# Three unused tiles that shift the start addresses of a matmul-bound kernel's operands

## The chip, the cores and the metric

The kernel runs on the eight cores of one Trainium2 chip. Each core computes 256 of the 2,048 rows with a full copy of the weights; the cores exchange nothing. The metric is the device time of the slowest core in microseconds (us). Engines are named as in the profile: PE (matmuls), PEld (PE's weight loads), DVE, ACT, POOL, and SP, which here only issues transfers.

## The reference

```python
def reference(...):
    x = L0_attn_hidden_states                      # (2, 1024, 512)
    xn = layernorm(x)                              # over the last axis
    # branch s
    approx_up = xn @ up_w.T                        # S = 128
    delta = xn @ gate_w.T - local_point
    approx_out = approx_up @ local_approx_output.T
    for idx in range(6):
        m = idx + 1
        dterm = exp(log(abs(delta)) * m - discount_factor[idx])
        if m % 2 == 1: dterm = dterm * sign(delta)
        tmp = dterm * approx_up
        if m > 4: tmp = tmp * (abs(delta) <= 2.5)
        approx_out = approx_out + tmp @ fuse_weight[:, :, idx].T
    s = approx_out + (silu(xn @ ffn_gate_w.T) * (xn @ ffn_up_w.T)) @ ffn_down_w.T      # F = 1248
    # branch g: weights are integers -1, 0, 1 with a scale for each row
    g = silu((silu(xn @ gate_w2.T) * (xn @ up_w2.T)) @ down_w2.T)                      # F = 1792
    return x + s * g
```

## The kernel before

Work is laid out by hand, engine by engine, with semaphores between them. SBUF tiles are allocated one behind the other in the order of the `sb(...)` calls, and that order alone sets their addresses.

A core normalises its 256 rows (DVE, ACT, POOL), turns them over on PE and holds them as `[128, 4, 256]`: four slices of H = 512 by 256 rows. The result is kept in parts, so that products keep single precision: `xhi` and `xlo` in fp32r, a high part and what is left over, and `xhi16` and `xlo16` in f16.

The two feed-forward networks are cut into 24 units of 128 hidden columns, 14 of the integer network (A) and 10 of the float network (B), in the order of the table ORDER. A unit has three steps on PE:

- gate and up (`gate_up`, `times` at L552, `some` at L557): the weights' 128 x 128 pieces are loaded, and a part of x moves through, 256 columns. A unit of A takes 16 such matmuls in f16 (`wint` with `xhi16` and `xlo16`), a unit of B 24 in fp32r (`whi` with `xhi` and `xlo`, `wlo` with `xhi`).
- silu and product: ACT (L338) and DVE (L488) make `h32`, ACT rounds it to the high part (L345), DVE subtracts for the low part (L502): `hhi16`, `hlo16` for A, `hhi`, `hlo` for B.
- down (`down`, L644), two units later: a part of h is loaded, 128 x 128, and the down weights move through, 512 columns. A unit of A takes 4 matmuls, one of B 6, into banks of the tile `turned`.

In names such as `gate<-xhi,wint` of a matmul the first name behind the arrow is the operand that moves, and the second is the one that was loaded.

Weights come by SP's queue into `raw`, whole units of 768 KB behind the first three; ACT and DVE turn them into `wint` and `wdown` (A) or `whi` and `wlo` (B). The first products of x with the local weights (`lhi`, `llo`) and the first unit of B are interleaved (`local_and_first`). DVE makes the seven Taylor terms `thi`, `tlo` between the units, from `up` and `delta`. After the last unit PE adds the Taylor products (`taylor`, L652: terms loaded, `fhi` and `flo` moving, 512 columns, at the very end 256) and the last down step (`last_down`, L660); DVE multiplies by g, adds x, and SP writes the result from `xn`.

Of the kernel before, what the change touches and what calls it, by code (L numbers as in the profile page):

```python
# [6 lines left out]
P = 128  # L7
F32 = mybir.dt.float32
# [58 lines left out]
def build(nc, x, wA, wB, wlocal, wfuse, vec, dscale, out):  # L67
    with ExitStack() as ctx:
        def sb(name, shape, dt):
            return ctx.enter_context(nc.sbuf_tensor(name, shape, dt))  # L70
# [7 lines left out]
        xrow = sb("xrow", [P, RT, H], F32)  # L78
        xn = sb("xn", [P, RT, H], F32)
        res = xn  # L80
        xhi = sb("xhi", [P, KT, ROWS], F32R)
        xlo = sb("xlo", [P, KT, ROWS], F32R)
        xhi16 = sb("xhi16", [P, KT, ROWS], F16)
# [7 lines left out]
        ident = sb("ident", [P, P], F32)  # L91
        idle = sb("idle", [P, ROWS], F16)

        raw = sb("raw", [P, RAW, CHUNK], F32)
        wint = sb("wint", [P, INTS, 2 * CW], F16)
        wdown = sb("wdown", [P, WD, CW], F16)
# [18 lines left out]
        unscale = sb("unscale", [P, 1], F32)  # L115
        shrink = sb("shrink", [P, 1], F32)

        sg = sb("sg", [P, 2, ROWS], F32)
        h32 = sb("h32", [P, 2, ROWS], F32)
        hhi = sb("hhi", [P, HB, ROWS], F32R)  # L120
# [619 lines left out]
```

## Time and profile before

| what | value |
|---|---|
| median of the runs | 105.53 us (lowest 105.2 us) |
| profiled execution, its own time | 106.41 us |
| its span on the slowest core (core 2) | 104.6 us |
| spans of the eight cores | 103.2 to 104.6 us |
| PE busy | 99.2 us (95%) |
| DVE busy | 73.4 us (70%) |
| ACT busy | 53.1 us (51%) |
| HBM read, written | 22.04 MB, 0.52 MB |

The span runs from the first to the last instruction on a core; the time of an execution lies 1.8 us above it here. A matmul's end is modelled in the profile, so durations of single matmuls overlap; a start is recorded. The chain of work that ended last follows the last instruction back, at each step to what released it, or to the one before it on its engine, and its pieces don't overlap.

### The profile page before, as it was taken

Reading aid. Unit: us, or ns where it says so; the run is one execution under the profiler, and the core shown is the slowest. Engines: PE = TensorE matmul, PEld = TensorE weight load, DVE = VectorE, ACT = ScalarE, POOL = GpSimd, SP = SyncE. Lnnn points to the kernel's source line nnn. Section 1 sums busy time; section 2 is a strip of 40 time slices with the busy share of each in tenths; the row PEclk is TensorE's granted clock in tenths of the full one; section 3 lists DMA queues with packets and bytes.
Section 4 is the critical chain, followed back from the end, with each engine's and each line's share of the span. In section 5 each row is a group of like instructions: output and inputs, shape, how many; then the busy total and the mean of one; then the engine's idle time right before and its main releaser. Section 6 shows DMA issues by size and latency. Waiting matters only on the chain.

```text
span 104.6 us, 1898 instructions; the slowest of 8 cores (103.2 to 104.6 us)
## 1 busy us (share of the span) xinstructions
PE 99.2 (95%) x690; PEld 82.6 (79%) x690; DVE 73.4 (70%) x160; ACT 53.1 (51%) x114; POOL 6.0 (6%) x16
## 2 busy tenths in 40 slices
PE   5987999999999999999999999999999999999980
PEld 4765989978977887897789788789777788688870
DVE  0586959959896995995596975397677896602471
ACT  5184776178239547843765663556456734330000
POOL 2075430000000000000000000000000000000000
PEclk9999999999999999999999999999999999999999
DMA  3969999999999999999999999998300000000202
GB/s 44 210 146 289 285 317 280 330 317 341 339 291 299 336 310 333 328 336 301 314 332 319 305 325 294 354 323 298 143 20 0 9 0 0 0 0 0 100 5 95
DMA packets 6344, 22.67 MB, mean 217 GB/s; under 512 B 832, under 2 KB 1344, under 8 KB 6336
## 3 DMA queue, kind: packets, MB, share of 16 engines
q1 hardware_dynamic: 6336, 22.57, 68.7%
q8 instruction: 5, 0.08, 0.3%
q14 instruction: 3, 0.02, 0.1%
HBM read 22.04 MB, written 0.52 MB: 216 GB/s over the span
## 4 chain that ended last, share of the span: by engine, by line
PE 83%; DMA 9%; SPq 3%; DVE 1%; issue 1%; ACT 1%; DVEq 0%
PE gate L552 24%; PE up L552 24%; PE turned L644 24%; DMA raw<-in_wB 9%; PE turned L652 7%; PE gate L652 2%; SPq L228 1%; SPq L230 1%; SPq L226 1%; PE gate L660 1%; DVE wlo L395 1%; PE turned L660 1%; ACT whi L306 1%; DVE h L527 0%; SPq L234 0%
## 5 line engine op out<-in xcount | busy, mean ns | idle before, releaser
L345 ACT ACTIVATE hhi<-h 128x256 f16<-128x256 f32 (+1 forms) x24 | 10.0, 416 | 26.2 <-DVE h L488 26.2
L395 DVE TENSOR_TENSOR wlo<-raw,whi 128x512 fp32r<-128x512 f32 x30 | 19.7, 687 | 3.4 <-ACT whi L306 3.0
L306 ACT ACTIVATE whi<-raw 128x512 fp32r<-128x512 f32 x30 | 17.7, 619 | 2.2 <-DMA raw<-in_wB 2.2
L488 DVE SCALAR_TENSOR_TENSOR h<-up,vecs,sg 128x256 f32<-128x256 f32 x14 | 6.7, 481 | 6.9 <-PE up L552 6.1
L502 DVE TENSOR_TENSOR hlo<-h,hhi 128x256 f16<-128x256 f32 (+1 forms) x24 | 10.1, 419 | 1.0 <-ACT hhi L345 1.0
L644 PE MATMUL turned<-wdown,hhi 128*128 128x512 f16 x28 | 10.7, 381 | 0.0
L644 PE MATMUL turned<-wdown,hlo 128*128 128x512 f16 x28 | 10.6, 379 | 0.0
L403 DVE TENSOR_SCALAR wint<-raw 128x1024 f16<-128x1024 int32 x14 | 9.6, 683 | 0.0
L299 ACT ACTIVATE wdown<-raw 128x512 f16<-128x512 int32 x14 | 8.6, 615 | 0.0
L552 PE MATMUL gate<-xhi,wint 128*128 128x256 f16 x56 | 8.4, 273 | 0.0
L552 PE MATMUL gate<-xlo,wint 128*128 128x256 f16 x56 | 8.4, 273 | 0.0
L552 PE MATMUL up<-xhi,wint 128*128 128x256 f16 x56 | 8.4, 273 | 0.0
L552 PE MATMUL up<-xlo,wint 128*128 128x256 f16 x56 | 8.4, 273 | 0.0
L552 PEld LDWEIGHTS gate<-xhi,wint 128*128 128x128 f16 x56 | 5.2, 98 | 3.8 <-issue 1.1
L338 ACT ACTIVATE sg<-gate,vecs 128x256 f32<-128x256 f32 x14 | 6.5, 462 | 2.5 <-PE gate L552 2.5
L644 PE MATMUL turned<-whi,hhi 128*128 128x512 f32 x18 | 7.6, 425 | 0.0
L644 PE MATMUL turned<-whi,hlo 128*128 128x512 f32 x18 | 7.1, 396 | 0.0
L644 PE MATMUL turned<-wlo,hhi 128*128 128x512 f32 x18 | 7.1, 394 | 0.0
L552 PE MATMUL gate<-xhi,whi 128*128 128x256 f32 x40 | 6.9, 293 | 0.2 <-DVE wlo L395 0.2
L552 PEld LDWEIGHTS gate<-xhi,whi 128*128 128x128 f32 x40 | 5.9, 188 | 1.2 <-issue 0.5
L488 DVE SCALAR_TENSOR_TENSOR h<-up,sg 128x256 f32<-128x256 f32 x10 | 4.2, 423 | 3.4 <-PE up L552 3.2
L552 PE MATMUL up<-xhi,whi 128*128 128x256 f32 x40 | 6.3, 279 | 0.0
(119 smaller groups left out, 187.8 us busy)
## 6 DMA issues: line engine op xcount, KB each, us to landing
raw<-in_wA SPq DMA_DIRECT2D x14, 768.0 KB, 13.9
raw<-in_wB SPq DMA_DIRECT2D x7, 768.0 KB, 13.4
raw<-in_wB SPq DMA_DIRECT2D x9, 256.0 KB, 9.2
fraw<-in_wfuse SPq DMA_DIRECT2D x3, 512.0 KB, 15.6
xrow<-in_x SPq DMA_DIRECT2D x2, 256.0 KB, 3.1
lraw<-in_wlocal SPq DMA_DIRECT2D x2, 128.0 KB, 5.3
lraw<-in_wlocal SPq DMA_DIRECT2D x1, 256.0 KB, 6.9
fraw<-in_wfuse SPq DMA_DIRECT2D x1, 256.0 KB, 13.4
```

Source lines behind the costliest of these rows:

```text
L299: act.activation(wdown[:, a % WD, :], raw[:, u % RAW, DOWN].bitcast(I32), ACT.Copy).then_inc(s_wdown, 1)
L306: act.activation(whi[:, b % WB, PARTS[p]], raw[:, u % RAW, PARTS[p]], ACT.Copy).then_inc(s_whi[p], 1)
L338: act.activation(sg[:, u % 2, :], banks(u)[0][:, 0:ROWS], ACT.Silu, scale=vecs[:, GSC + NTH[u]:GSC + NTH[u] + 1] if ORDER[u] == "A" else 1 ...
L345: act.activation(parts_of_h(u)[0][:, u % HB, :], h32[:, u % 2, :], ACT.Copy).then_inc(s_hhi, 1)
L395: dve.tensor_tensor(wlo[:, b % WB, part], raw[:, u % RAW, part], whi[:, b % WB, part].bitcast(F32), ALU.subtract).then_inc(s_wlo[p], 1)
L403: dve.tensor_scalar(wint[:, a % INTS, :], raw[:, u % RAW, 0:2 * CW].bitcast(I32), 1.0, None, ALU.mult)\
L488: dve.scalar_tensor_tensor(out=h32[:, u % 2, :], in0=banks(u)[1][:, 0:ROWS], scalar=vecs[:, USC + NTH[u]:USC + NTH[u] + 1] if ORDER[u] == ...
L502: dve.tensor_tensor(low, h32[:, u % 2, :], high if ORDER[u] == "A" else high.bitcast(F32), ALU.subtract)\
L552: ins = pe.matmul(bank[:, 0:ROWS], w[:, k * P:(k + 1) * P], rows[:, k, :], start=(first and k == 0), stop=(final and k == KT - 1))
L644: ins = pe.matmul(acc[i][:, :], h[:, u % HB, i * P:(i + 1) * P], w, start=(n == 0 and p == 0), stop=(last and p == len(passes) - 1))
L652: ins = pe.matmul(bank, a[:, m, rows], w[:, m, cols], start=(start and m == terms[0] and p == 0), stop=(close and m == terms[-1] and p == 2))
L660: ins = pe.matmul(bank, h[:, u % HB, rows], w[:, cols], start=False, stop=(p == len(passes) - 1))
```

## The change

Three tiles that nothing reads or writes are allocated: 32 bytes in each partition ahead of the parts of x, 96 bytes ahead of the raw weights, 96 bytes ahead of the tiles of h and of the terms. All instructions, their order, their semaphores and all DMAs stay as they are.

```diff
         res = xn
+        gap_x = sb("gap_x", [P, 8], F32)
         xhi = sb("xhi", [P, KT, ROWS], F32R)
         xlo = sb("xlo", [P, KT, ROWS], F32R)
...
         idle = sb("idle", [P, ROWS], F16)
 
+        gap_w = sb("gap_w", [P, 24], F32)
         raw = sb("raw", [P, RAW, CHUNK], F32)
         wint = sb("wint", [P, INTS, 2 * CW], F16)
...
         shrink = sb("shrink", [P, 1], F32)
 
+        gap_h = sb("gap_h", [P, 24], F32)
         sg = sb("sg", [P, 2, ROWS], F32)
```

The allocation puts the tiles at these starts (bytes in a partition; slices of all of them lie a multiple of 128 bytes apart):

| tiles | start before | its remainder by 128 | start after | its remainder by 128 |
|---|---|---|---|---|
| xrow, xn | 16512, 20608 | 0 | 16512, 20608 | 0 |
| xhi, xlo, xhi16, xlo16 | 24704, 28800, 32896, 34944 | 0 | 24736, 28832, 32928, 34976 | 32 |
| ident, idle | 37216, 37728 | 96 | 37248, 37760 | 0 |
| raw, wint, wdown, whi, wlo | 38240 to 111968 | 96 | 38368 to 112096 | 96 |
| lraw (later g), lhi, llo, fraw, fhi, flo, vecs, dsb | 136544 to 192096 | 96 | 136672 to 192224 | 96 |
| sg, h32, hhi, hlo, hhi16, hlo16 | 195328 to 207104 | 0 | 195552 to 207328 | 96 |
| up, delta, near, thi, tlo | 208640 to 219904 | 0 | 208864 to 220128 | 96 |

Of the small tiles, those of the statistics (bn to unused) move by 32 bytes, and those between vecs and shrink keep their remainders.

## Rows read from the trace of the kernel before

**Rows 1.** Head of the page: span, busy time of engines, granted clock in 40 slices.
```profile
span 104.6 us, 1898 instructions; the slowest of 8 cores (103.2 to 104.6 us)
...
PE 99.2 (95%) x690; PEld 82.6 (79%) x690; DVE 73.4 (70%) x160; ACT 53.1 (51%) x114; POOL 6.0 (6%) x16
...
PEclk9999999999999999999999999999999999999999
```

**Rows 2.** The list of cores: span, granted clock of TensorE.
```profile
core 2: 104.6 us, clock 1.000
```

**Rows 3.** The chain that ended last: start us, us, engine, what, line.
```profile
4.46 9.07 DMA raw<-in_wB
...
15.16 1.64 PE gate L552 x12
...
21.29 1.45 PE turned L644 x6
...
23.62 0.87 PE up L552 x8
24.50 1.40 PE turned L644 x6
25.89 1.40 PE gate L552 x12
...
30.10 0.89 PE gate L552 x8
...
31.86 0.86 PE turned L644 x4
...
98.66 1.08 PE gate L652 x9
...
101.57 0.43 DVE h L527
...
102.03 0.42 DVE xn L542
```

**Rows 4.** Groups by form on PE and PEld: count | busy us, mean ns | idle before.
```profile
L552 PE MATMUL gate<-xhi,wint 128*128 128x256 f16 x56 | 8.4, 273 | 0.0
...
L552 PEld LDWEIGHTS gate<-xhi,whi 128*128 128x128 f32 x40 | 5.9, 188 | 1.2 <-issue 0.5
...
L552 PEld LDWEIGHTS gate<-xhi,wint 128*128 128x128 f16 x56 | 5.2, 98 | 3.8 <-issue 1.1
...
L644 PEld LDWEIGHTS turned<-whi,hhi 128*128 128x128 f32 x18 | 3.4, 188 | 0.5
...
L644 PEld LDWEIGHTS turned<-wdown,hhi 128*128 128x128 f16 x28 | 2.7, 98 | 2.1
```

**Rows 5.** Timeline, 50 to 58 us, PE and PEld: start us, us, instruction.
```profile
51.22 0.38 PE L644 MATMUL turned<-wdown,hlo 128*128 128x512 f16 x1
51.44 0.60 PE L552 MATMUL gate<-xhi,wint 128*128 128x256 f16 x4
...
54.35 0.39 PE L644 MATMUL turned<-wlo,hhi 128*128 128x512 f32 x1
54.59 0.64 PE L552 MATMUL gate<-xhi,whi 128*128 128x256 f32 x4
...
51.22 0.53 PEld L552 LDWEIGHTS gate<-xhi,wint 128*128 128x128 f16 x4
...
54.36 0.65 PEld L552 LDWEIGHTS gate<-xhi,whi 128*128 128x128 f32 x4
```

**Rows 6.** Groups by form on DVE.
```profile
L395 DVE TENSOR_TENSOR wlo<-raw,whi 128x512 fp32r<-128x512 f32 x30 | 19.7, 687 | 3.4 <-ACT whi L306 3.0
...
L488 DVE SCALAR_TENSOR_TENSOR h<-up,vecs,sg 128x256 f32<-128x256 f32 x14 | 6.7, 481 | 6.9 <-PE up L552 6.1 <-ACT sg L338 0.5 <-DVE vecs L450 0.3
...
L530 DVE TENSOR_TENSOR xn<-xn,xrow 128x512 f32<-128x512 f32 x2 | 1.4, 693 | 0.1
```

## The prediction

> **What bounds the kernel now.** I read the page's head first. The span is 104.6 us and PE is busy for 99.2 us of it, with the granted clock at 90% of its full level or more in every slice; the eight cores lie between 103.2 and 104.6 us, so none stands apart [rows 1]. The list of cores makes it exact: core 2, the profiled one, has a granted clock of 1.000, which is the level of 2.4 GHz [rows 2]. The reader is to see that no other engine comes near: DVE, the next, is busy for 70% [rows 1]. Then the chain of work that ended last, in order of time. Until 15.16 us it is the issuing of transfers, the landing of the first weights of branch B (9.07 us) and what is made of them; from 15.16 to 101.5 us it is PE alone, block behind block, without a wait worth a row; behind it stand two DVE operations of 0.43 and 0.42 us and the last output [rows 3]. So 86.4 of 104.6 us are the mere sum of matmul durations, and whatever a tile's address does to a matmul is paid in full. What it does to DVE or ACT is paid only at the end.
>
> The rate of matmuls is to be read from the chain, since the mean of one in a group (273 ns for the f16 gate matmul) is a modelled, overlapping duration [rows 4]. Twelve fp32r matmuls with 256 columns take 1.40 us, 117 ns each; eight f16 ones take 0.87 us, 109 ns each; six fp32r ones with 512 columns take 1.40 us, 233 ns each; four f16 ones with 512 columns take 0.86 us, 215 ns each [rows 3]. 256 columns at 2.4 GHz are 106.7 ns. So f16 runs at 2 to 3 ns over the clock, fp32r at 10 ns over it for 256 columns and at 20 ns for 512: fp32r has an excess that grows with the columns.
>
> **The change part by part.** It adds three tiles that no instruction touches. No instruction is added, removed or moved on any engine, nor a semaphore or a DMA; only start addresses differ (the table in the section on the change). The parts of x, which are the moving operand (the first name behind the arrow) of all gate and up matmuls, go from remainder 0 to 32. h and the terms, which are the loaded operand of all down and Taylor matmuls, go from 0 to 96. Weights, loaded for gate and up and moving for down and Taylor, keep 96, and so do the landing places of all weight transfers; xrow, where x lands, and xn, from which the result leaves, do not move at all. So no DMA row can change for reason of an address.
>
> The trace holds two remainders, 0 and 96, in both roles, and that is the evidence on which I rest.
>
> Moving operand at 0 against 96. fp32r with x at 0: 1.40 us for 12 x 256 columns, 0.456 ns a column. fp32r with weights at 96: 1.40 us for 6 x 512, 0.456 ns a column [rows 3]. f16 with x at 0: 0.87 / 2048 columns = 0.425 ns; with weights at 96: 0.86 / 2048 = 0.420 ns [rows 3]. No difference to be seen.
>
> Loaded operand at 96 against 0. A weight load takes 188 ns for whi at 96, and 188 ns for hhi at 0; in f16 98 ns for wint at 96 and 98 ns for hhi16 at 0 [rows 4]. No difference either.
>
> The pair of both. While one matmul streams, the weights of the next are loaded, so two reads of SBUF run at once. Before, the pairs by remainder are (moving 0, loading 96) in gate and up and (96, 0) in down and Taylor. After, they are (32, 96) and (96, 96). The second already occurs where a down block ends and a gate block begins: the moving wlo at 54.35 us has the load of whi beside it from 54.36 us, and the next matmul starts 0.24 us later; in f16 the moving wdown at 51.22 us has the load of wint beside it and is followed after 0.22 us [rows 5]. Those are the 233 and 215 ns of any such matmul, so (96, 96) costs nothing that these rows resolve. The pair (32, 96), and remainder 32 itself, stand in no row. They carry the larger share of the time, and the uncertainty is here.
>
> The sum from 15.16 us on, with durations of the rows, before and after:
> - 216 fp32r matmuls of 256 columns with x moving (9 units of B x 24): 216 x 117 ns = 25.3 us. Bounds: the slowest rows of this shape are 1.08 us for 9 in the last part, 120 ns each, with weights at 96 moving [rows 3]; that would be +0.65 us. The fastest rate seen for 256 columns is that of f16, 109 ns: -1.7 us. I take 0.
> - 224 f16 matmuls of 256 columns (14 units of A x 16): 224 x 109 = 24.4 us. Bounds: the slowest block is 0.89 us for 8 [rows 3], 111 ns: +0.45 us; the clock itself, 106.7 ns: -0.5 us. I take 0.
> - 90 fp32r matmuls of 512 columns with h or terms loaded (9 down x 6, 33 Taylor, 3 of the last down): 90 x 233 = 21.0 us. Bounds: the slowest block is 1.45 us for 6 [rows 3], which has a wait in it: +0.75 us; the f16 rate, 215 ns: -1.6 us. I take 0, by the pair (96, 96) above.
> - 56 f16 matmuls of 512 columns: 12.0 us; bounds 2% more, as 0.89 us against 0.87 us [rows 3], +0.25 us, and the clock's 213 ns, -0.1 us. I take 0.
> - 24 fp32r matmuls of 256 columns in the last part: 24 x 120 = 2.9 us; bounds the 3 ns between the two remainders' rows, up or down, 0.1 us either way. I take 0.
> These are 85.6 of the 86.4 us; the rest is the matmul of the bounds and the starts of blocks.
>
> DVE and ACT. A 512-column TENSOR_TENSOR takes 687 ns with all operands at 96 (wlo) and 693 ns with all at 0 (xn<-xn,xrow) [rows 6]. A remainder of 32 stands in no row. If it cost these engines 6 ns per operation, as 693 against 687, PE hides it: DVE's h waits 6.9 us in all for PE [rows 6], and at the chain's end stand two operations, so at most 0.01 us. Were that cover gone and DVE the bound, 24 units with about 4 such operations each would give 0.6 us.
>
> The sum is 0 us: 104.6 us of span again. The profiled execution took 106.41 us, 1.8 us over its span, which the change doesn't touch either; it stands 0.9 us over the median of the three runs, 105.53 us. I predict that median, 105.5 us.
>
> A rule that bears on what could be gained: the rows show f16 at 109 and 215 ns and fp32r at 117 and 233 ns [rows 3]. The Trainium skill (TensorE: Matmul & The Clock Gate, section "Wait — 56ns, not 53.3ns?") has matmuls of a warm array start N / 2.4 GHz plus about 2.5 ns apart. By that rule the f16 rows agree and the fp32r rows don't, and if the fp32r excess were a thing of addresses, its going would be worth what the faster rival below gives.
>
> **The rivals.**
> Faster: the excess of fp32r is a collision between the moving read and the weight load, and another distance between them takes it away. Place: all fp32r matmuls from 15.16 us on. Worth: 216 x (117 - 109) + 90 x (233 - 215) = 1.7 + 1.6 = 3.3 us, 102.2 us; from 2.1 us on it would show as faster. For it: the excess is real and in every fp32r block. Against it: it grows with the moving columns (10 ns, 20 ns) while the load beside them is the same 188 ns, and it is the same for distances of 32 and 96 bytes.
>
> Slower: x at 32 and weights at 96 stand 64 bytes apart, a distance that no pair has now, and if the two reads meet there in the same part of SBUF, one waits for the other. Place: the 216 + 224 gate and up matmuls. Price: what fp32r loses now to whatever slows it, once more, 10 ns per 256 columns: 440 x 10 = 4.4 us, 109.9 us. It decides from 2.1 / 440 = 4.8 ns a matmul on. For it: the pair is untried, and it stands in half of PE's time. Against it: pairs 32, 96 and 0 bytes apart show no trace of such a meeting, and loads start wherever the matmul before lets them, so that exact distances would not hold.
> Beside that: PE has two independent read ports to SBUF by the Trainium skill (SBUF — State Buffer, section "Who interferes with whom"), and by this rule neither this rival nor the faster one would exist. The trace agrees as far as its pairs go (117 ns and 233 ns at any of them).
>
> Slightly slower: a start at 96 instead of 0 has a small fixed price that only short fp32r matmuls show: the last part's 120 ns against 117 ns. If remainder 32 has it too, 216 x 3 = 0.65 us, 106.2 us. For it: those 24 are the only 256-column matmuls with a moving operand at 96. Against it: they alternate between loads of thi and tlo in another rhythm, and 6 x 512 at 96 shows no fixed price.
>
> That the change doesn't do what it says: another rounding of the tiles' sizes would leave remainders as they were. The table of addresses excludes it.
>
> **How the numbers follow.** No effect: 0.70. Slightly slower: 0.10. Slower by the untried pair: 0.12, of which 0.11 lies beyond 2%. Faster: 0.08, of which 0.07 lies beyond 2%. About 2% is what a measurement of this kernel can tell from no change. That makes 0.07 faster, 0.82 same, 0.11 slower. The range holds no effect with the measurement's own spread (105.2 us the lowest, 106.4 us the profiled one), the slightly slower case, the sum of the upper bounds of single edits (+0.65 + 0.45 + 0.75 = 1.9 us) and about a third of the faster rival: 104.4 to 107.4 us.
>
> **What would show each step right or wrong.** Right: in the chain 1.40 us for 12, 0.87 us for 8, 1.40 us for 6 and 0.86 us for 4, and weight loads of 188 and 98 ns. The slower rival shows as gate and up blocks of 1.52 us for 12 and 0.95 us for 8 with down blocks unchanged; the faster one as fp32r blocks of 1.31 us. If only blocks of 512 columns change, the loaded operand's remainder was it, and my reading of the rows at the blocks' ends was wrong. A median beyond 107.6 or below 103.4 us would make the prediction wrong, as would a PE that waits in the chain for DVE or ACT.

## The result, and the profile after

The changed kernel takes 105.05 us in the median of 20 runs, the kernel before 105.52 us in the median of 20. The ratio is 0.996, with a 95% interval of 0.994 to 0.9979. That is within 2%, so "no change" by the bound of the prediction, but it is not nothing: the interval ends below 1. The profiled execution took 105.33 us with a span of 103.6 us on its slowest core, core 5.

The chain of waits of the changed kernel on core 5 (start us, us, engine, what, line; lines are 3 higher than before):

```profile
23.81 1.38 PE turned L647 x6
25.19 1.39 PE gate L555 x12
26.58 1.36 PE up L555 x12
...
30.20 0.87 PE up L555 x8
31.07 0.86 PE turned L647 x4
...
44.45 1.41 PE gate L555 x12
45.86 1.41 PE up L555 x12
...
89.36 4.81 PE turned L655 x21
...
94.85 2.72 PE turned L655 x12
97.57 1.07 PE gate L655 x9
```

Blocks of the chain before that [rows 3] leave out:

```profile
27.30 1.40 PE up L552 x12
...
90.26 4.90 PE turned L652 x21
```

Against these and [rows 3]: the f16 blocks are the same to the hundredth, 0.87 us for 8 and 0.86 us for 4. The fp32r blocks are not. Up is down from 1.40 to 1.36 us for 12 at 26.58 us, but 1.41 us for 12 at 45.86 us; down is 1.38 us for 6 at 23.81 us; the 21 Taylor matmuls took 4.90 us before and take 4.81 us; the 256-column ones of the last part are where they were, 1.07 us for 9 against 1.08 us.

The loads and the other engines, by form (count | busy us, mean ns | idle before):

```profile
L398 DVE TENSOR_TENSOR wlo<-raw,whi 128x512 fp32r<-128x512 f32 x30 | 19.8, 687 | 3.1 <-ACT whi L309 2.8
...
L491 DVE SCALAR_TENSOR_TENSOR h<-up,vecs,sg 128x256 f32<-128x256 f32 x14 | 6.7, 482 | 6.7 <-PE up L555 5.9 <-ACT sg L341 0.5 <-DVE vecs L453 0.3
...
L555 PEld LDWEIGHTS gate<-xhi,whi 128*128 128x128 f32 x40 | 5.9, 189 | 1.1 <-issue 0.2
...
L555 PEld LDWEIGHTS up<-xhi,wint 128*128 128x128 f16 x56 | 5.5, 98 | 0.6
```

Weight loads take 189 and 98 ns as in [rows 4], DVE's forms 687 and 482 ns against 687 and 481 ns in [rows 6]. So in these rows nothing but the gap from one fp32r matmul to the next has moved.

A chain's blocks round to 10 ns. From here on I use gaps: the time from a matmul's start to the next one's start, from the trace, averaged over a block without its first and last gap, and the median over the cores. The block of the last 24 and all of PE's work from the fourth unit of B on (from the start of its first matmul to the start of the last matmul of the program, some 75 us in which PE waits for nobody) repeat within 0.1 us from core to core, but for a stray core or two, where the time of an execution varies by 0.5 us and more. A down block has only six matmuls, and its average moves by up to 1 ns with the gaps that are left out. The distance below is the start of the loaded operand less the start of the moving one, as a remainder by 128 bytes; the matmuls alone, further down, show that the remainder by 256 tells more.

```
kernel              distance of      gate, up   distance of      down    Taylor   last 24     fourth B unit
                    gate and up      256 col.   down, Taylor     512     512      256 col.    to the end
before              96               116.9 ns   32               233.8   233.3    119.8 ns    75.52 us
changed             64               115.6      0                230.7   228.0    120.0       75.13
changed, again      64               115.6      0                230.6   228.0    120.0       75.13
all shifted by 32   64               115.8      0                230.6   228.0    120.0       75.13
only x              64               114.8      32               233.1   233.8    120.1       75.10
only h and terms    96               117.0      0                230.6   227.5    120.0       75.22
x 96, h 32          0                119.5      64               231.3   228.8    117.8       75.62
weights, h at 88    88               114.2      0 (both at 88)   234.5   233.1    120.4       75.18
```

The change is worth 0.39 us from the fourth unit of B on, between the medians over the cores (of the 16 cores, before's core 0 has 75.92 us and the others 75.52 to 75.66 and 75.13 to 75.19 us). Summed by kind of matmul from start to start, 0.11 us of it come from gate and up (20.04 to 19.93 us), 0.11 us from down (10.92 to 10.81 us) and 0.17 us from Taylor (7.89 to 7.72 us). Ahead of it, some 90 matmuls of the local weights and of the first B units went from 116.7 to 113.3 ns on most cores where PE isn't waiting, another 0.3 us. The medians of the times differ by 0.47 us; the rest is inside what the first 24 us vary by. In many executions of the kernels below, and of before beside them, dies had a granted clock of 0.84 and the time was 119 us, so for e1 to e7 no ratio of times decides, and I read the gaps on cores with a clock of 0.99 or more.

### The profile page after: what moved, and what is told of

It is laid out like the page before. It is cut to its first block, busy times and chain, and to the rows that moved or that the text cites. A ratio compares the mean times of both kernels' runs of the same rounds, so it can differ in the third digit from the quotient of the medians.

```text
span 103.6 us, 1898 instructions; the slowest of 8 cores (102.1 to 103.6 us)
## 1 busy us (share of the span) xinstructions
PE 98.3 (95%) x690; PEld 81.9 (79%) x690; DVE 73.6 (71%) x160; ACT 52.9 (51%) x114; POOL 6.2 (6%) x16
## 4 chain that ended last, share of the span: by engine, by line
PE 90%; DMA 4%; DVE 2%; issue 0%; SPq 0%
PE up L555 26%; PE gate L555 26%; PE turned L647 24%; PE turned L655 7%; DMA xrow<-in_x 4%; PE gate L655 2%; PE gate L560 2%; PE turned L674 1%; PE gate L663 1%; DVE bn L374 1%; PE turned L663 1%; PE turned L677 1%; PE up L560 0%; DVE h L530 0%; DVE xn L545 0%
## 5 line engine op out<-in xcount | busy, mean ns | idle before, releaser
L555 PE MATMUL gate<-xlo,whi 128*128 128x256 f32 x40 | 6.3, 279 | 0.0
```

The source lines that it names most:

```text
L555: ins = pe.matmul(bank[:, 0:ROWS], w[:, k * P:(k + 1) * P], rows[:, k, :], start=(first and k == 0), stop=(final and k == KT - 1))
```

## The experiments

### One gap at a time

Only the gap ahead of x; the second gap makes the shift behind it 128 bytes in all, so that the weights stay at 96 and h and the terms at 0:

```diff
+        gap_x = sb("gap_x", [P, 8], F32)
         xhi = sb("xhi", [P, KT, ROWS], F32R)
...
+        gap_w = sb("gap_w", [P, 24], F32)
         raw = sb("raw", [P, RAW, CHUNK], F32)
```

> x at 32, weights at 96, h and terms back at 0: only the gap ahead of the parts of x. Theory D (the two reads of PE, the moving one and the load of the next weights, get in each other's way, and the distance of their starts decides; a multiple of 64 bytes is better than 32): gate and up blocks of fp32r as in the changed kernel (down to 1.36 us for 12, 113 ns each, in the early units), down and Taylor blocks as before (1.40 us for 6, 4.90 us for 21); about 0.3 us faster than before, ratio 0.997. Theory A (each tile's own remainder matters, no pair): the same gate and up gain, so this run alone doesn't tell them apart. If the gain is only noise between executions: no block changes.

The timed ratio is 1.0032 (0.9998 to 1.0066) and decides nothing. Two cores of the profile can be read. The chain on core 4:

```profile
24.17 1.36 PE gate L554 x12
25.53 1.36 PE up L554 x12
...
43.43 1.37 PE gate L554 x12
44.81 1.36 PE up L554 x12
...
60.43 1.41 PE up L554 x12
...
88.10 4.92 PE turned L654 x21
```

Gate and up gain, in more units than in the changed kernel (the unit at 43.43 us is one of those that took 1.41 us there), and down and Taylor stay as before (4.92 us for 21). The term is the one expected; its size is 0.42 us from the fourth B unit on (75.52 to 75.10 us), all of it in gate and up (20.04 to 19.61 us).

> Only the gap ahead of x. The blocks seen on undisturbed cores (gate and up 114.8 ns on average against 116.9 ns before, down and Taylor unchanged) give 216 x 2.1 ns = 0.45 us less: ratio 0.996. If the gate and up gain were hidden, 1.000.

All eight cores of this profile have a mean granted clock of 0.83 to 0.84, and the ratio of 1.1278 decides nothing, so that the gain of x alone rests on two cores. What these cores show instead stands below, beside those of the gap ahead of h.

Only the gap ahead of h (96 bytes):

```diff
+        gap_h = sb("gap_h", [P, 24], F32)
         sg = sb("sg", [P, 2, ROWS], F32)
```

> x back at 0, weights at 96, h and terms at 96: only the gap ahead of h. Theory D: down and Taylor blocks of fp32r as in the changed kernel (1.37 to 1.40 us for 6, 4.81 us for 21), gate and up at 1.40 us for 12 as before; ratio 0.998. Theory that only x matters: nothing changes, 4.90 us for 21.

> Only the gap ahead of h. Down blocks 230.3 ns against 233.7 ns before, Taylor 227.5 ns against 233.3 ns: 54 x 3.4 + 33 x 5.8 ns = 0.37 us less, ratio 0.9965.

No ratio came of either. In both profiles, on 6 and on 8 cores, gate and up keep 117 ns, and Taylor is at 227.5 ns, 4.79 us for 21; 75.22 to 75.25 us, 0.3 us less than before against 0.37 us expected: 0.10 us in down, 0.19 us in Taylor, nothing in gate and up. The chain of the second, core 5:

```profile
53.34 1.40 PE gate L553 x12
54.74 1.40 PE up L553 x12
...
88.82 4.79 PE turned L653 x21
...
94.30 2.72 PE turned L653 x12
```

So each edit alone gives 0.42 and 0.3 us, and both together 0.39 us: the gains don't add. Down and Taylor keep theirs (0.28 us), and it is gate and up that fall back, from 0.43 us with x alone to 0.11 us. The blocks of single units show where. With both, of the seven B units from the fourth on three settle at 113.3 ns in up and four at 117.8 ns; with x alone only one of the seven stays at 117.8 ns. The down blocks ahead of them end otherwise, and at distance 64 that seems to decide which of two rhythms the next block falls into; the fine table below shows the same choice after different blocks.

The cores with the lower clock have a result of their own. Here is the profile of x alone once more (core 4: a stretch, then blocks of the chain), and behind it the chain of h alone on core 3:

```profile
core 4: us, PE busy (x) PEld busy (x) DVE busy (x) ACT busy (x) POOL busy (x), PEclk, DMA share, GB/s
58.00:88.00 30.00, 30.00 (x192) 24.18 (x190) 18.61 (x40) 14.14 (x30) 0.00 (x0) 0.81 0.53 154
...
78.66 1.60 PE gate L554 x12
...
101.39 5.51 PE turned L654 x21
```

```profile
78.53 1.60 PE gate L553 x12
...
101.26 5.51 PE turned L653 x21
```

At a granted clock of 0.81 the addresses make no difference. All 28 such cores of the profiles of x alone, of h alone and of the shifted kernel below take 88.1 us from the fourth B unit on, with gate and up at distance 64 or 96 and with down and Taylor at 32 or 0. Their fp32r matmuls start 133.3 ns apart with 256 columns and 262.5 ns apart with 512, f16 ones with 256 columns 131.3 ns. That clock is 0.8125 unrounded; 256 and 512 columns at this share of 2.4 GHz are 131.3 and 262.6 ns, so fp32r's excess is 2 ns or nothing there. So the effect of the addresses and nearly all of the excess belong to the full clock. The kernel before itself has no profile at the lower one, but each of its pairs is among these, and by them the change gains nothing there.

### The same distances at other remainders

```diff
+        gap_x = sb("gap_x", [P, 16], F32)
...
+        gap_w = sb("gap_w", [P, 24], F32)
...
+        gap_h = sb("gap_h", [P, 24], F32)
```

> x at 64, weights at 0, h and terms at 0: every distance as in the changed kernel (64 and 0), every remainder 32 bytes further on. Theory D: the same blocks and the same time as the changed kernel, ratio to before 0.996. Theory A (a tile's own remainder): other blocks; with the loaded h at 0, which is its remainder before, down and Taylor are back at 1.40 and 4.90 us.

All eight cores of it have the lower clock and the blocks told of above, 1.60 us for 12 and 5.51 us for 21, so it can't tell the two theories apart. A second profile of the same kernel can.

> x at 64, weights, h and terms at 0, as in the third experiment: distances as in the changed kernel, all remainders 32 bytes further. Theory D: fp32r gate and up blocks hold 113.3 or 117.8 ns a matmul, down 227 to 232 ns, the last part 120 ns; ratio to before 0.996. Theory A, a tile's own remainder: down and Taylor back at 233 ns, since h is at 0 as before.

Four of its cores have the full clock. The chain of core 0:

```profile
53.49 1.37 PE gate L555 x12
54.87 1.36 PE up L555 x12
...
69.69 1.41 PE gate L555 x12
71.10 1.41 PE up L555 x12
...
88.95 4.81 PE turned L655 x21
...
94.44 2.72 PE turned L655 x12
97.16 1.07 PE gate L655 x9
```

Every remainder is another than in the changed kernel, and h is back at 0, as before the change; yet the blocks are those of the changed kernel, down to which units take 1.41 us, and the 75.13 us are the same to the hundredth on two of the four cores (75.19 us on core 1, and 75.68 us on core 5, a stray one). That rules out theory A, a tile's own remainder, for starts at multiples of 32: the distance does it.

### The distances exchanged

x at 96, weights at 96, h and terms at 32 (gaps of 24, 8 and 8 floats).

> x at 96, weights at 96, h and terms at 32: distances of the changed kernel exchanged (gate and up 0, down and Taylor 64). Theory D with 64 bytes as the period: as the changed kernel, ratio 0.996. With 128 bytes as the period the two distances act apart: if 64 is the good one, down gains more and gate and up less. Theory that 32 as x's own remainder is what helps: gate and up back at 1.40 us for 12.

Its median was 105.84 us; the ratio of 0.89 decides nothing either. The chain of its slowest core, core 2:

```profile
54.04 1.43 PE gate L555 x12
55.47 1.44 PE up L555 x12
56.91 0.88 PE turned L647 x4
...
89.73 4.80 PE turned L655 x21
...
95.22 2.75 PE turned L655 x12
97.97 1.06 PE gate L655 x9
```

Distance 0 is the worst for 256 columns (120.0 ns in every up block) and 64, as it stands here, is nearly as good as 0 for 512 (228.8 ns in Taylor). The 24 of the last part, now at 64, fall to 117.8 ns. In all 75.62 us, 0.1 us more than before: so 64 bytes are not the period, and which distance is good depends on the columns.

### Matmuls alone

Three kernels with nothing but matmuls, from one moving and one loaded tile at chosen offsets (`m` and `l`, in bytes); in the first two all blocks have 36 matmuls:

```python
for b, (m, l, cols, width) in enumerate(BLOCKS):
    for t in range(TURNS):
        k = t % 4
        start = m // 4 + k * 256
        first = l // 4 + k * 128
        ins = pe.matmul(bank[b % 2][0:width, 0:cols], loaded[:, first:first + width],
                        moving[:, start:start + cols], start=(t == 0), stop=(t == TURNS - 1))
```

> A kernel of matmuls alone, nothing of the reference but its shapes: 64 blocks of 36 fp32r matmuls with 256 columns, moving operand at remainders 0 to 112 by 16 bytes, loaded operand likewise, no other engine at work. Theory D: the time of a block depends on the distance of the two remainders alone, lowest (113 ns a matmul) at distances of 0 and 64, 117 ns at 32 and 96. Theory A: rows or columns of the table of 8 x 8 stand out, not its diagonals. If neither counts: 117 ns everywhere.

Five blocks with x's part played by a moving operand at 32 and loads at 32, 48, 64, 80 and 96, as stretches of core 7 (stretch, its us, PE busy; 36 matmuls start in each):

```profile
core 7: us, PE busy (x), PEclk, DMA share, GB/s
93.30:97.62 4.32, 4.32 (x39) 1.00 0.00 0
97.62:101.88 4.26, 4.26 (x39) 1.00 0.02 4
101.88:106.14 4.26, 4.26 (x39) 1.00 0.00 0
106.14:110.37 4.23, 4.23 (x38) 1.00 0.00 0
110.37:114.47 4.10, 4.10 (x39) 1.00 0.00 0
```

4.32 us for 36 is 120 ns, at distance 0; 4.10 us is 114 ns with the block's start and 113.3 ns once it has settled, at distance 64. No other engine works, and the DMA queues are all but still. Distance 0 was expected to be among the lowest and is the highest here. The table of gaps has diagonals rather than rows or columns: all four places with a load 64 bytes beyond a moving start have 113.3 ns. But the places with the load 64 bytes short of it have 117.8, 113.3, 113.3 and 118.3 ns: there are two rhythms there. Nor are all diagonals of one value: distance 0 has 120.0 ns with starts at 32, 64 and 96, and 116.7 to 118.3 ns at 16, 48, 80 and 112. So at odd multiples of 16 the remainder itself counts too. On all eight cores each value is the same to 0.1 ns, but for the first block, in which the pace still changes (119 to 205 ns).

> Matmuls alone, nothing of the reference but its shapes: 16 pairs of remainders by 32 bytes with 512 columns; 256 columns with distances 0 to 960 bytes by 64 either way; and 256 and 512 columns with loads of 32 and 64 columns instead of 128. Theory D: 227 to 229 ns at 512 columns for distances 0 and 64, 233 ns for 32 and 96; the shorter the load, the less there is to meet, so with loads of 32 columns the excess over the clock shrinks from 6 to 10 ns to near the 2 to 3 ns of f16. Theory that the moving read alone causes the excess: loads of 32 columns leave 113 to 117 and 227 to 233 ns.

```
512 columns, ns from start to start     load at 0    32       64       96
moving at 0                             226.7        233.4    233.4    234.3
moving at 32                            233.3        226.7    233.4    233.4
moving at 64                            228.9        233.3    226.7    233.4
moving at 96                            233.3        228.9    233.3    226.7

loads of 32 columns, moving at 0, 32, 64, 96:   256 columns 113.3, 117.3, 116.6, 117.6
                                                512 columns 231.6, 232.7, 231.7, 233.3
```

The diagonal again, and [rows 3]'s 233 ns of down beside the changed kernel's 227 to 232 ns is this table's step from (96, 0) to distance 0. The second half of the theory fell: a load of 32 columns (108 ns on PEld against 189 ns) does not bring fp32r near f16. But the load's length does change which pace a pair has: at distance 0 it is 113.3 ns in place of 120.0 ns for 256 columns, and 231.6 ns in place of 226.7 ns for 512. A part of the excess never goes: 113.3 and 226.7 ns are 6.7 and 13.3 ns over the clock, the least seen at any distance.

With loads at 64, 320, 576 and 832 and moving at 0 the settled gaps were 117.8, 113.3, 113.3 and 113.3 ns, at 192, 448, 704 and 960 always 117.8 ns. With the two exchanged, moving at 64 and so on by 256 had always 117.8 ns, and at 192 and so on always 113.3 ns. Distances that are multiples of 256 had 120.0 to 120.2 ns, those 128 more 118.2 to 118.8 ns. So the period looks like 256 bytes, not 128; what ran ahead varied along, so it isn't proven.

The table with 512 columns says the same: 64 bytes apart it has 233.4 ns with the load beyond the moving start, and 228.9 ns with the load short of it. Counted by 256, gate and up stood at 224 before and at 64 in the changed kernel, down and Taylor at 160 and at 0, and the kernel with the distances exchanged had 0 and 192. The matmuls alone have 116.7 ns at 224 (256 columns, starts at multiples of 32), 113.3 or 117.8 ns at 64 and at 192, and with 512 columns 233.3 ns at 160, 226.7 ns at 0 and 228.9 ns at 192. These are the paces that all those kernels show, 228.8 ns of Taylor in the exchanged one among them, which distance 64 by 128 leaves open.

> Matmuls alone, nothing of the reference but its shapes: fp32r with 256 and with 512 columns at 32 distances by 4 bytes (start of the loaded operand minus start of the moving one), the 256-column block three times with other matmuls ahead of it, and f16 with 256 columns at 8 distances by 16 bytes. Theory D, as the first two tables left it: only the distance by 128 bytes counts; 512 columns 226.7 ns at distance 0 and 228 to 234 ns elsewhere; 256 columns 120 ns at 0, and at 64 either 113.3 or 117.8 ns by what ran ahead; f16 109 ns at every distance. Open: whether a distance between the multiples of 16 gives 113.3 ns whatever ran ahead.

```
distance, bytes   256 columns: after a block   the same, after    the same, moving and load        512 columns
                  of 256 columns, exchanged    six of 512 col.    exchanged (distance negative)
0                 120.0                        120.0              120.0                            227.7
32                118.3                        118.4              116.6                            233.5
64                113.3                        117.7              117.8                            233.1
76                113.3                        113.3              117.4                            233.1
88                113.4                        113.3              120.0                            233.4
100               119.9                        119.9              120.8                            226.6
120               119.5                        119.6              121.4                            226.6
```

The first row's first block ran after 512 columns too. f16, with 256 columns, had 109.1 or 109.2 ns at all eight distances: no dependence. Between the multiples of 16 there are more good places, 88 for 256 columns and 100 and 120 for 512, and values are not the same with the two exchanged, so at this fineness it is no longer the distance alone.

### A try at a better version

fp32r weights, h and terms at 88 by an offset of six floats inside tiles, x at 0:

```diff
+        def at_88(name, count, size, dt, gap):
+            sb("gap_" + name, [P, gap // 4], F32)
+            tile = sb(name, [P, count * size + 8], dt)
+            return tile[:, 6:6 + count * size].rearrange("p (n c) -> p n c", n=count)
...
-        whi = sb("whi", [P, WB, CHUNK], F32R)
-        wlo = sb("wlo", [P, WB, CHUNK], F32R)
+        whi = at_88("whi", WB, CHUNK, F32R, 96)
+        wlo = at_88("wlo", WB, CHUNK, F32R, 224)
```

> A try at a better version: x at 0, all fp32r weights, h and terms at 88 (three of four 32-byte steps of allocation plus an offset inside the tiles; raw weights and f16 tiles at 0 or 96). Gate and up distance 88, where the fine table had 113.3 and 113.4 ns whatever ran ahead, down and Taylor distance 0. If only the distance counts: gate and up 113.3 ns in all blocks against 115.6 ns on average in the changed kernel, 216 x 2.3 ns = 0.5 us less than it, about 104.6 us, ratio to before 0.991. If the fine table's value hangs on the history of matmuls too, gate and up blocks lie between 113 and 120 ns and the time within 0.5 us of the changed kernel's either way.

> The changed kernel once more, beside the try: blocks as in its first profile to 0.1 ns, since they do not depend on the chip but on distances; ratio to before 0.996.

Here the times can be compared: 0.993 (0.9894 to 0.9967) for the try, 0.994 (0.9904 to 0.9977) for the changed kernel. They can't be told apart. The try's chain on its slowest core:

```profile
53.55 1.38 PE gate L557 x12
54.93 1.36 PE up L557 x12
...
69.78 1.38 PE gate L557 x12
71.16 1.36 PE up L557 x12
...
77.75 1.41 PE turned L649 x6
...
88.87 4.90 PE turned L657 x21
```

Gate and up did what the fine table promised: up has 1.36 us for 12 in all but one unit from the fourth on, 114.2 ns on average with gate. But down and Taylor, at distance 0 with both operands at 88, lost what the change had won (4.90 us for 21). Distance 0 gives 227 ns where both starts are multiples of 32, not at 88, where down has 234.5 ns. What is won in one half goes in the other: 75.18 us against 75.13 us.

## Why the prediction was right or wrong

The forecast time of 105.5 us stands 0.45 us above the median of 105.05 us, inside the range, and the case of no change within 2% came true. That PE alone decides, that f16, DMA, DVE and ACT don't move, and that the loads stay at 188 and 98 ns, was so. The forecast of exactly no effect was wrong: there is one, of 0.4%, of the other sign than the slight one that I gave a chance. That the case of no change held is owed to the smallness of the effect, not to the reasoning for the zeros of the fp32r terms.

The step that failed is "Those are the 233 and 215 ns of any such matmul, so (96, 96) costs nothing that these rows resolve". It was a single matmul each, read from a timeline of 10 ns steps, at a block's end; in a run of such matmuls that pair takes 227 ns in fp32r, 6 ns less than before. And "No difference to be seen" between x at 0 and weights at 96 compared two pairs, distances 96 and 32, which both give 0.456 ns a column (117 and 233 ns) by chance; I took the agreement of two values for independence of all. In g1 and g2 the diagonals show what the rows before could not, having two distances only.

Term by term, against the sum's zeros: 216 matmuls of gate and up went from 116.9 to 115.6 ns, some 0.3 us less; 90 with 512 columns by 3 to 5 ns, some 0.35 us less; the others nothing. These sum to 0.6 us for all units; the 75.52 and 75.13 us leave out the first three. Two readings beside the sum were slips as well: the chain isn't without a wait from 15.16 us on, as its blocks of 12 at 15.16 and 18.20 us took 1.64 and 1.62 us against 1.40 us, and of the 6.9 us that DVE's h stood idle 6.1 us were for PE [rows 6].

The faster rival had the mechanism in its outline, an excess of fp32r of which a part goes with another distance between the moving read and the load, and the price wrong: 3.3 us, as if all of the excess went. 6.7 and 13.3 ns of it stay at every distance. What I held against it, that the excess grows with the columns while the load is the same, is true, and still the distance matters; so it was no argument against an effect of distance. The Trainium skill (SBUF — State Buffer, section "Who interferes with whom") has PE's two reads independent; the trace agrees for f16 (109.1 or 109.2 ns at eight distances) and not for fp32r at the full clock (113.3 to 120 ns by the two starts, nothing else changed), and the measurement decides.

The slower rival had it upside down: 64 bytes apart, the untried pair, is the best for 256 columns, 113.3 or 117.8 ns, and the collision that it feared is at distance 0, 120 ns. There it cost 3.1 ns, not 10, against before.

The slightly slower rival read the last part's 120 ns as the price of a moving start at 96. It is a matter of distance too: those 24 have 119.8 ns at distance 32 (160 by 256), 120.0 ns at 0, and 117.8 ns at 64 (192 by 256), with the moving start at 96 in all three.

The rule on f16 in the Trainium skill (TensorE: Matmul & The Clock Gate, section "Wait — 56ns, not 53.3ns?") held in f16 at the full clock: 106.7 + 2.5 ns, worked out from it for 256 columns, against 109.1 or 109.2 ns.

Why fp32r depends on the distance is open. Shown is that it needs no other engine and no transfer (g1 has only PE at work), that it is exact on eight cores, that the length of the loads shifts it without ending it, and that it is gone, with nearly all of the excess, at a granted clock of 0.81. That would fit a limit beside PE's own clock that only the full pace meets, but no run tests it. Open too is how what ran ahead picks between 113.3 and 117.8 ns at distance 64.

## What to carry to other kernels

Where PE is the bound, multiplies in fp32r and has its full clock, the starts of the moving and of the loaded operand are worth 3 to 6% of a matmul: with starts at multiples of 32, distance 0 for 512 columns (227 against 233 ns), and for 256 columns the load 64 bytes beyond the moving start (113 to 118 against 117 to 120 ns), and not 0 there. Count the distance with its sign and by 256 bytes. It costs a few unused bytes, and with mixed precision the gain is diluted, here to 0.4%; with the clock at 0.81 the pairs seen made no difference. Read such things from blocks of equal matmuls and divide; one gap in a timeline doesn't resolve them.

## What the runs showed of the hardware

- fp32r matmuls run at 113.3 ns for 256 columns and 226.7 ns for 512 at the best of the pairs tried, 17/16 of what the clock of 2.4 GHz gives; f16 at 109.1 or 109.2 ns at the eight distances tried.
- At a granted clock of 0.81 the same fp32r matmuls start 133.3 and 262.5 ns apart at all pairs seen there, 2 ns and nothing over what that clock gives.
- A block of equal fp32r matmuls falls into a rhythm after five to ten of them (gaps of 113, 116, 118, 120 ns in turn before the change, a steady 113 or 118 after it), the same on nearly all cores; at distance 64 which one it is differs with the block ahead. Two edits that help alone need not add up: 0.42 and 0.3 us alone, 0.39 us together.
